# Edge messages of the first graph convolution kept in DRAM and loaded again in the second

## The chip, the cores and the metric

The kernel runs on one core of a Trainium2 chip. The core has five engines with an instruction stream each: TensorE (PE; its weight loads are shown as PEld), VectorE (DVE), ScalarE (ACT), GpSimd (POOL) and SyncE (SP). They share SBUF, and TensorE writes its results to PSUM. A name with a q behind it, as ACTq or SPq, stands for transfers that the engine issues. The metric is the device time of one execution in microseconds (us), as the median over the runs.

## The reference

Two graph networks follow each other on 12,500 nodes with 96 features and 412,500 edges (200,000 edges in both directions, and a loop at each node). The first network is two convolutions that use the same edge messages `e`. The second builds a message of both end nodes and of the edge's features, and normalises it over all edges. Cut to what matters here:

```python
def _gine_conv(x, src, dst, e, W1, b1, W2, b2):
    msg = relu(x[src] + e)
    agg = segment_sum(msg, dst, num_segments=x.shape[0])
    h = x + agg
    h = relu(h @ W1 + b1)
    return relu(h @ W2 + b2)

e = relu(edge_attr @ W_l0 + b_l0) @ W_l1 + b_l1
h = relu(_gine_conv(x, src, dst, e, W00, b00, W01, b01))
h = relu(_gine_conv(h, src, dst, e, W10, b10, W11, b11))
```

All of it is float32. `e` is the same array in both convolutions; only the rows `x[src]` differ.

## The kernel before

The kernel makes three passes over all edges, `edge_pass("conv0")`, `edge_pass("conv1", stats=True)` and `edge_pass("last")` (lines 1837 to 1841), and then `finish`, which computes the output rows. The edges are sorted by target node and cut into tiles of 128. A slab is 26 tiles; 124 slabs make the pass, four of them (V) an iteration, 31 iterations in all. A slab is worked in seven chunks, six of four tiles and one of two, so there are 28 chunks an iteration (Q) and 868 a pass.

The steps of a chunk are these. GpSimd gathers the source rows of each tile with one indirect DMA of 128 rows of 384 bytes (`gather`, line 264; its row numbers are a column of the SBUF tile `early_idx`), 3,224 in each pass. SP loads the edges' weights as rows (`load_rows`). TensorE multiplies them with the hidden weights (`hidden`, line 543), ScalarE applies the ReLU (`relu_hidden`, line 556), and TensorE multiplies again, in float32, into a PSUM bank `ps_pre` (line 1309): this is `e`. VectorE adds the gathered rows to it (`add_gathered`, line 641). ScalarE and VectorE then cut ReLU of the sum into three bf16 parts (lines 582, 589, 595, 600), and TensorE sums these over the edges of each target node with a one-hot matrix (`segment`, line 606; the matrix is built in line 1385). In conv1 a second hidden matmul and ReLU (`features`, `relu_features`) and statistics on VectorE (line 628) are added, which the third pass needs. Node stages, the dense layers on finished nodes, are interleaved with the chunks (`node_stages`).

Each engine's order is written out by `staged` (line 108): a plan is a list of steps with a lag in chunks. TensorE runs hidden rows at lag 0, `pre` at 1, the window's turn at 4 and the segment sum at 3; ScalarE the ReLUs at 0, the second part at 2 and the message's ReLU at 1; VectorE the third part at 3, the one-hot matrix and first subtraction at 2, the statistics at 0 and the add at 1. The banks of `ps_pre` are two, and so are those of the hidden tiles.

GpSimd's loop is `gpsimd_windows`. Before a chunk's gathers it waits until the add of the same chunk one iteration earlier has freed the buffer, and for the row numbers. Before the first and third gather of a chunk it also waits on TensorE, in conv0 from the fourth iteration on (`NEAR = 3`), in the other passes from the start:

```python
if i == 0:
    sem, count = "seg", Q * k + q - 4 - (6 if opening(k) else 0)
elif i == 2:
    sem, count = "pre", Q * k + q - 1 - (4 if opening(k) else 0)
```

So it runs at most some five chunks ahead of the segment sums. VectorE's add in turn waits for the gathers of its chunk (`add_rows`):

```python
v.wait_ge(s[f"got{j}{g}"], 16 * (t1 - t0) * (k + 1))
add_gathered(v, j, q, q % 2, Q * k + q)
```

## Time and profile before

| what | value |
| --- | --- |
| time, median of 3 runs | 12,209.71 us (12,207.5 to 12,210.12) |
| span of the profiled execution | 14,691.4 us |
| mean granted clock of TensorE in it | 0.667 |
| gathers issued by GpSimd | 9,672 |
| DMA traffic in it | 647.55 MB, mean 44 GB/s |

The profiled execution is one run under the profiler. Its span, from the first to the last instruction, is 14,691.4 us and the only time of its own that is known; it is longer than the timed median by 2,481.7 us. In the rows of a timeline the first number is the start in us from the span's start, the second the length, then come engine, line, operation, written tile and read tiles; brackets hold the idle time before it and what ended that. A group's row has the count, the busy time in us and the mean in ns, and behind the second bar the idle time ahead of the group.

### The profile page before, as it was taken

What the parts mean: (1) busy time and instruction counts of PE and PEld (TensorE: products, weight loads), DVE (VectorE), ACT (ScalarE), POOL (GpSimd) and SP (SyncE); (2) the same over time, 40 slices, a digit from 0 to 9 for tenths busy, and PEclk for the clock granted to TensorE, in tenths of its full rate; (3) what the DMA queues carried; (4) which work ended last, traced back from release to release, by engine and by line L of the source; (5) the groups of instructions that cost most, each with busy time, mean ns of one, the idle gap of its engine ahead of it and who ended that gap; (6) DMA issues with size and microseconds to landing.
All of it is one profiled execution on the core that took longest, in us unless ns stands there. A gap on an engine that the chain in (4) does not pass through costs nothing. (4 is left out here: it accounts for less than half of the span.)

```text
span 14691.4 us, 164775 instructions
## 1 busy us (share of the span) xinstructions
PE 9543.3 (65%) x34164; PEld 6790.2 (46%) x34164; DVE 7533.7 (51%) x15604; ACT 4925.7 (34%) x11020; POOL 9148.4 (62%) x9725
## 2 busy tenths in 40 slices
PE   3666666666666677777777777766555555555556
PEld 2544444444444444455555555544444444444444
DVE  3433434334333444455555555556666666666666
ACT  2322222222222333333333333333333333333333
POOL 6466666666666566666666666656666666666665
PEclk9999999999999655555555555555555555555555
DMA  3111111111111211122222222211122222212122
GB/s 80 32 40 40 40 41 40 41 40 40 41 40 40 54 42 43 43 47 45 46 46 46 47 46 45 47 43 41 42 45 43 44 43 44 44 44 44 43 44 47
DMA packets 580837, 647.55 MB, mean 44 GB/s; under 512 B 411208, under 2 KB 411689, under 8 KB 579722
## 3 DMA queue, kind: packets, MB, share of 16 engines
q0 software_dynamic: 309504, 476.02, 15.5%
q1 hardware_dynamic: 219142, 139.69, 3.9%
q10 hardware_dynamic: 51712, 27.54, 0.7%
q14 instruction: 432, 3.54, 0.1%
q8 instruction: 47, 0.77, 0.0%
HBM read 604.68 MB, written 39.43 MB: 44 GB/s over the span
## 5 line engine op out<-in xcount | busy, mean ns | idle before, releaser
L1309 PE MATMUL ps_pre<-w_e,conv_hid 97*128 97x96 f32 x12896 | 3268.4, 433 | 2144.1 <-DVE conv_part L600 1554.4
L1309 PEld LDWEIGHTS ps_pre<-w_e,conv_hid 97*128 97x128 f32 x12896 | 2873.9, 326 | 2886.6 <-issue 2393.8
L1309 PE MATMUL ps_pre<-last_w_q,last_hid 128*128 128x96 f32 x6448 | 1627.8, 432 | 1540.8 <-issue 935.3
L1309 PEld LDWEIGHTS ps_pre<-last_w_q,last_hid 128*128 128x128 f32 x6448 | 1440.1, 327 | 1928.3 <-issue 1605.6
L264 POOL DMA_INDIRECT early_got<-in_x_rows,early_idx x1612 | 1524.3, 946 | 960.5 <-issue 439.0
L264 POOL DMA_INDIRECT early_got<-h_rows,early_idx x1612 | 1520.8, 943 | 944.2 <-issue 478.3
L264 POOL DMA_INDIRECT early_got<-p_rows,early_idx x1612 | 1520.4, 943 | 926.6 <-issue 463.3
L264 POOL DMA_INDIRECT last_got<-p_rows,early_idx x1612 | 1520.8, 943 | 905.0 <-issue 430.5
L264 POOL DMA_INDIRECT conv_got<-h_rows,early_idx x1612 | 1520.8, 943 | 884.0 <-issue 435.6
L264 POOL DMA_INDIRECT conv_got<-in_x_rows,early_idx x1612 | 1520.7, 943 | 853.1 <-issue 447.1
L582 ACT ACTIVATE conv_part<-ps_pre 128x384 bf16<-128x384 f32 x1736 | 816.0, 470 | 3676.9 <-DVE ps_pre L641 2405.4
L606 PE MATMUL ps_win<-conv_part,conv_hot 128*112 128x288 bf16 x6448 | 1904.0, 445 | 0.6 <-DVE conv_part L600 0.5
L556 ACT ACTIVATE conv_hid<-ps_hid 96x512 f32<-96x512 f32 x1736 | 972.8, 560 | 2311.5 <-remote 1488.0
L641 DVE TENSOR_TENSOR ps_pre<-ps_pre,early_got 128x384 f32<-128x384 f32 x1302 | 697.2, 536 | 1982.9 <-remote 697.7
L1385 DVE TENSOR_TENSOR conv_hot<-ps_own,rel 128x448 bf16<-128x448 f32 x1736 | 1016.2, 585 | 1082.3 <-remote 359.4
L543 PE MATMUL ps_hid<-conv_row,w_hid 12*96 12x512 bf16 x1736 | 1084.7, 625 | 545.4 <-issue 343.6
L606 PEld LDWEIGHTS ps_win<-conv_part,conv_hot 128*112 128x112 bf16 x6448 | 1290.7, 214 | 78.0 <-DVE conv_part L600 2.5
L641 DVE TENSOR_TENSOR ps_pre<-ps_pre,conv_got 128x384 f32<-128x384 f32 x868 | 466.5, 537 | 1469.3 <-remote 715.4
L628 DVE BATCH_NORM_STATS2 conv_parts<-conv_feat 96x6 f32<-96x512 f32 x868 | 563.8, 649 | 782.4 <-issue 460.0
L606 PE MATMUL ps_win<-last_part,last_hot 128*112 128x291 bf16 x3224 | 964.0, 450 | 0.6 <-DVE last_part L600 0.5
L595 ACT CAST conv_part<-ps_pre 128x384 bf16<-128x384 f32 x1736 | 787.7, 454 | 469.8 <-DVE ps_pre L589 269.7
L600 DVE TENSOR_TENSOR conv_part<-ps_pre,conv_part 128x384 bf16<-128x384 f32 x1736 | 905.0, 521 | 77.7 <-issue 65.4
(255 smaller groups left out, 10572.7 us busy)
## 6 DMA issues: line engine op xcount, KB each, us to landing
conv_row<-ea_parts SPq DMA_DIRECT2D x372, 84.5 KB
last_row<-ea_parts SPq DMA_DIRECT2D x372, 84.5 KB
early_got<-in_x_rows,early_idx POOLq DMA_INDIRECT x1612
conv_got<-in_x_rows,early_idx POOLq DMA_INDIRECT x1612
early_got<-h_rows,early_idx POOLq DMA_INDIRECT x1612
conv_got<-h_rows,early_idx POOLq DMA_INDIRECT x1612
early_got<-p_rows,early_idx POOLq DMA_INDIRECT x1612
last_got<-p_rows,early_idx POOLq DMA_INDIRECT x1612
```

The costliest lines, as they stand in the source:

```text
L264: gp.indirect_dma_start(to[:, t * C:(t + 1) * C], None, table, bass.IndirectOffsetOnAxis(index[:, t:t + 1], 0)).then_inc(sem, 16)
L543: pe.matmul(ps["hid"][0][0:HC, 0:nt * P], w_hid[:], row[r][AT:AT + K, t0 * P:(t0 + nt) * P], start=True, stop=True).then_inc(s["hid"], 1)
L556: act.activation(hid[b][0:C, 0:nt * P], ps["hid"][0][0:C, 0:nt * P], ACT.Relu).then_inc(s["rhid"], 1)
L582: act.activation(part_of(q, 0, nt)[:, :, 0:C], m3, ACT.Relu).then_inc(s["part0"], 1)
L595: act.copy(part_of(q, 1, nt)[:, :, 0:C], tiles_of(ps["pre"][b], nt, C)).then_inc(s["part1"], 1)
L600: v.tensor_tensor(part_of(q, 2, nt)[:, :, 0:C], tiles_of(ps["pre"][b], nt, C), part_of(q, 1, nt)[:, :, 0:C], ALU.subtract).then_inc(s["par ...
L606: return pe.matmul(bank[0:W, 0:3 * M].rearrange("p (i c) -> p i c", i=3), hot_b[:, t * W:(t + 1) * W], parts, start=start, stop=stop)
L628: v.bn_stats(parts[:, c * 6:(c + 1) * 6], feat[b][:, 0:nt * P]).then_inc(s["bn"], 1)
L641: v.tensor_tensor(at, at, got[j][:, t0 * C:(t0 + nt) * C], ALU.add).then_inc(s["add"], 1)
L1309: mm = pe.matmul(ps["pre"][q % 2][:, t * C:(t + 1) * C], hid[q % 2][0:P if last else C1, t * P:(t + 1) * P], w_q[j % U][:, c * C:(c + 1) * ...
L1385: v.tensor_tensor(hot[q % 2][:, 0:nt * W].rearrange("p (t w) -> p t w", w=W), iota[:, 0:W].unsqueeze(1).to_broadcast([P, nt, W]), rel[:, b ...
```

## The change

In conv0 ScalarE copies each chunk's `e` from PSUM to one of four ring slots in SBUF (`keep_messages`) and stores it to a DRAM tensor `e_rows` (`store_messages`, 192 KB for a chunk of four tiles); VectorE's add waits for the copy in place of the matmul. In conv1 the hidden matmul, its ReLU and the matmul into `ps_pre` are left out, and with them the loads of the weight rows and GpSimd's wait on `pre`. ScalarE loads the chunk into the ring (`load_messages`, lag 0), its other steps move back by two chunks (`SHIFT`), and VectorE adds the loaded message and the gathered rows, both in SBUF, into PSUM (`add_loaded`). The features' matmul gets two banks. The tail of `staged` runs the last node stages between the last chunks' steps instead of ahead of them. Waits at the end of conv0 and conv1 are added for the stores and the features' ReLU. The core of the diff:

```diff
+ER = 4
+USES = Q // ER
...
-    for place, stage in side:
-        if place >= half and start < iters:
-            stage((iters - start) * parts - 1)
-    for q in range(max(lag for lag, _ in plan)):
+    rest = [(place - half, stage) for place, stage in side if place >= half and start < iters]
+    for q in range(max([lag for lag, _ in plan] + [place + 1 for place, _ in rest])):
+        for place, stage in rest:
+            if place == q:
+                stage((iters - start) * parts - 1)
...
-                hid = [sb(f"{name}_hid{i}", [P, CH * P], F32, st) for i in range(2)]
+                if last:
+                    e_ring = None
+                elif stats:
+                    e_all = sb(f"{name}_e_all", [P, ER * CH * C], F32, st)
+                    e_ring = [e_all[:, i * CH * C:(i + 1) * CH * C] for i in range(ER)]
+                else:
+                    e_ring = [sb(f"{name}_e_ring{i}", [P, CH * C], F32, st) for i in range(ER)]
+                hid = ([e_all[:, i * CH * P:(i + 1) * CH * P] for i in range(2)] if stats else
+                       [sb(f"{name}_hid{i}", [P, CH * P], F32, st) for i in range(2)])
...
+                feat_banks = [ps["feat"][0], ps["hid"][0]] if stats else None
+                SHIFT = 2
...
-                def load_rows(sp, r, slab):
+                def load_rows(sp, r, slab, weights=True):
-                    for i in range(3):
+                    for i in range(3 if weights else 0):
...
-                    need(pe, s["rf"], n)
-                    pe.matmul(ps["feat"][0][0:C, 0:nt * P], w_hid1[0:KE, 0:C], srow[r][:, t0 * P:(t0 + nt) * P],
+                    need(pe, s["rf"], free)
+                    pe.matmul(feat_banks[b][0:C, 0:nt * P], w_hid1[0:KE, 0:C], srow[r][:, t0 * P:(t0 + nt) * P],
...
-                    act.activation(feat[b][:, 0:nt * P], ps["feat"][0][0:C, 0:nt * P], ACT.Relu).then_inc(s["rf"], 1)
+                    act.activation(feat[b][:, 0:nt * P], feat_banks[b][0:C, 0:nt * P], ACT.Relu).then_inc(s["rf"], 1)
+                def keep_messages(act, k, q, b, n):
+                    nt, slot = CHUNKS[q % NC_][1], q % ER
+                    act.wait_ge(s["pre"], n + 1)
+                    need(act, s[f"est{slot}"], 16 * (USES * k + q // ER))
+                    act.copy(e_ring[slot][:, 0:nt * C], ps["pre"][b][:, 0:nt * C]).then_inc(s["ecp"], 1)
+                def store_messages(act, k, q, n):
+                    j, _, t0, nt = chunk(q)
+                    slot = q % ER
+                    act.wait_ge(s["ecp"], n + 1)
+                    act.nop(nofuse=True)
+                    act.dma_start(e_rows[bass.ds(k * V + j, 1), :, t0 * C:(t0 + nt) * C].rearrange("s p c -> (s p) c"),
+                                  e_ring[slot][:, 0:nt * C]).then_inc(s[f"est{slot}"], 16)
+                def load_messages(act, k, q, n):
+                    j, _, t0, nt = chunk(q)
+                    slot = q % ER
+                    need(act, s["add"], n + 1 - ER)
+                    act.nop(nofuse=True)
+                    act.dma_start(e_ring[slot][:, 0:nt * C],
+                                  e_rows[bass.ds(k * V + j, 1), :, t0 * C:(t0 + nt) * C].rearrange("s p c -> (s p) c")
+                                  ).then_inc(s[f"eld{slot}"], 16)
...
-                def add_gathered(v, j, q, b, n):
+                def add_gathered(v, j, q, b, n, ready):
-                    v.wait_ge(s["pre"], n + 1)
+                    v.wait_ge(ready, n + 1)
+                def add_loaded(v, j, k, q, b, free):
+                    t0, nt = CHUNKS[q % NC_]
+                    slot = q % ER
+                    v.wait_ge(s[f"eld{slot}"], 16 * (USES * k + q // ER + 1))
+                    need(v, s["part2"], free)
+                    v.tensor_tensor(ps["pre"][b][:, 0:nt * C], e_ring[slot][:, 0:nt * C], got[j][:, t0 * C:(t0 + nt) * C],
+                                    ALU.add).then_inc(s["add"], 1)
...
+                    if stats:
+                        pe.wait_ge(s["rf"], ITERS * Q)
...
+                        for slot in range(ER):
+                            act.wait_ge(s[f"est{slot}"], 16 * USES * ITERS)
...
-                        free("hid", k, j)
-                        if stats:
-                            free("f", k, j)
-                        load_rows(sp, r, k * V + j)
+                        free("f" if stats else "hid", k, j)
+                        load_rows(sp, r, k * V + j, weights=not stats)
...
-                        elif i == 2:
+                        elif i == 2 and not stats:
...
-                            pe.wait_ge(s[f"row{r}"], ROWS * (turn(k, j) + 1))
-                        hidden(pe, r, q, Q * k + q)
+                            pe.wait_ge(s[f"srow{r}" if stats else f"row{r}"], (48 if stats else ROWS) * (turn(k, j) + 1))
-                            if c == 0:
-                                pe.wait_ge(s[f"srow{r}"], 48 * (turn(k, j) + 1))
+                        else:
+                            hidden(pe, r, q, Q * k + q)
...
-                    staged(pe, ITERS, Q, [(0, hidden_rows), (1, pre), (4, turn_window), (3, segment)],
+                    staged(pe, ITERS, Q, [(0, hidden_rows), *([] if stats else [(1, pre)]), (4, turn_window), (3, segment)],
-                    plan = [(0, lambda k, q: relu_hidden(act, q, q % 2, Q * k + q, left(k, q)))]
-                    if stats:
-                        plan += [(0, lambda k, q: relu_features(act, q, q % 2, Q * k + q, left(k, q)))]
-                    plan += [(2, lambda k, q: second_part(act, q, q % 2, Q * k + q)), (1, message)]
+                    hidden_part = lambda k, q: relu_hidden(act, q, q % 2, Q * k + q, left(k, q))
+                    second = lambda k, q: second_part(act, q, q % 2, Q * k + q)
-                        plan += [(1, lambda k, q: square_message(act, q, q % 2, Q * k + q, left(k, q)))]
+                        plan = [(0, hidden_part), (2, second), (1, message),
+                                (1, lambda k, q: square_message(act, q, q % 2, Q * k + q, left(k, q)))]
+                    elif stats:
+                        plan = [(0, lambda k, q: load_messages(act, k, q, Q * k + q)),
+                                (SHIFT, lambda k, q: relu_features(act, q, q % 2, Q * k + q, left(k, q))),
+                                (SHIFT + 2, second), (SHIFT + 1, message)]
+                    else:
+                        plan = [(0, hidden_part), (2, second),
+                                (1, lambda k, q: keep_messages(act, k, q, q % 2, Q * k + q)), (1, message),
+                                (2, lambda k, q: store_messages(act, k, q, Q * k + q))]
-                           start=START, side=node_stages(act))
+                           start=START, side=[(place + (SHIFT if stats else 0), stage) for place, stage in node_stages(act)])
...
-                        add_gathered(v, j, q, q % 2, Q * k + q)
+                        if stats:
+                            add_loaded(v, j, k, q, q % 2, left(k, q))
+                        else:
+                            add_gathered(v, j, q, q % 2, Q * k + q, s["pre" if last else "ecp"])
```

## Rows read from the trace of the kernel before

**Rows 1.** Profile page, busy time of each engine over the whole span.

```profile
PE 9543.3 (65%) x34164; PEld 6790.2 (46%) x34164; DVE 7533.7 (51%) x15604; ACT 4925.7 (34%) x11020; POOL 9148.4 (62%) x9725
```

**Rows 2.** Groups by line, first of six: count, busy us, mean ns, idle before.

```profile
L264 POOL DMA_INDIRECT early_got<-in_x_rows,early_idx x1612 | 1524.3, 946 | 960.5 <-issue 439.0 <-remote 320.4 <-PE ps_win L606 120.0
```

**Rows 3.** Timeline of GpSimd, first and last of 30 gathers: start us, us.

```profile
105.29 0.94 POOL L264 DMA_INDIRECT conv_got<-in_x_rows,early_idx  x1 [0.31 <-issue]
...
141.48 0.95 POOL L264 DMA_INDIRECT early_got<-in_x_rows,early_idx  x1 [0.30 <-issue]
```

**Rows 4.** Timeline of GpSimd, first and last gather of each pass.

```profile
2.76 1.14 POOL L264 DMA_INDIRECT early_got<-in_x_rows,early_idx  x1 [2.33 <-DMA early_idx<-in_src_t]
...
4858.11 0.94 POOL L264 DMA_INDIRECT conv_got<-in_x_rows,early_idx  x1 [0.30 <-issue]
4879.71 0.94 POOL L264 DMA_INDIRECT early_got<-h_rows,early_idx  x1 [20.65 <-issue]
...
9727.86 0.94 POOL L264 DMA_INDIRECT conv_got<-h_rows,early_idx  x1 [0.30 <-issue]
...
9770.50 0.95 POOL L264 DMA_INDIRECT early_got<-p_rows,early_idx  x1 [23.62 <-issue]
...
14618.69 0.95 POOL L264 DMA_INDIRECT last_got<-p_rows,early_idx  x1 [0.30 <-issue]
```

**Rows 5.** Busy time in conv1 as a window: us, each engine, clock, DMA.

```profile
4879.70:9728.80 4849.10, 3574.11 (x12237) 2433.56 (x12237) 2490.81 (x5428) 1725.42 (x3786) 3041.53 (x3224) 0.50 0.20 46
```

**Rows 6.** Timelines around three gathers: VectorE operation and gather.

```profile
8184.38 0.35 DVE L918 TENSOR_TENSOR acc<-acc,nf_sq 128x192 f32<-128x192 f32 x1
...
8184.56 0.99 POOL L264 DMA_INDIRECT early_got<-h_rows,early_idx  x1 [0.30 <-issue]
...
14408.75 0.36 DVE L929 TENSOR_TENSOR nf_in<-nf_in,node_g 128x192 f32<-128x192 f32 x1
14408.94 0.98 POOL L264 DMA_INDIRECT last_got<-p_rows,early_idx  x1 [0.30 <-issue]
...
4950.44 0.57 DVE L641 TENSOR_TENSOR ps_pre<-ps_pre,early_got 128x384 f32<-128x384 f32 x1 [2.29 <-DMA conv_got<-in_x_rows,early_idx]
4950.52 0.95 POOL L264 DMA_INDIRECT early_got<-h_rows,early_idx  x1 [0.30 <-issue]
```

**Rows 7.** Timeline of GpSimd, a gather in conv0.

```profile
2003.66 0.94 POOL L264 DMA_INDIRECT early_got<-in_x_rows,early_idx  x1 [0.30 <-issue]
```

**Rows 8.** Windows behind that gather; the last column is GB/s.

```profile
2005.30:2005.81 0.51, 0.00 (x0) 0.00 (x0) 0.00 (x0) 0.00 (x0) 0.00 (x0) 1.00 0.45 96
2005.81:2006.40 0.59, 0.00 (x0) 0.00 (x0) 0.00 (x0) 0.00 (x0) 0.00 (x0) 1.00 0.00 0
```

**Rows 9.** Groups by line: a cast on ScalarE and the add on VectorE.

```profile
L595 ACT CAST conv_part<-ps_pre 128x384 bf16<-128x384 f32 x1736 | 787.7, 454 | 469.8 <-DVE ps_pre L589 269.7 <-issue 182.4
L641 DVE TENSOR_TENSOR ps_pre<-ps_pre,early_got 128x384 f32<-128x384 f32 x1302 | 697.2, 536 | 1982.9 <-remote 697.7 <-PE ps_pre L1309 414.6 <-DMA early_got<-h_rows,early_idx 329.5
```

**Rows 10.** Timeline of VectorE, the first add and two 28 chunks apart.

```profile
120.93 0.57 DVE L641 TENSOR_TENSOR ps_pre<-ps_pre,early_got 128x384 f32<-128x384 f32 x1 [1.30 <-PE ps_pre L1309]
...
461.32 0.57 DVE L641 TENSOR_TENSOR ps_pre<-ps_pre,early_got 128x384 f32<-128x384 f32 x1 [4.04 <-remote]
...
558.73 0.57 DVE L641 TENSOR_TENSOR ps_pre<-ps_pre,early_got 128x384 f32<-128x384 f32 x1 [1.77 <-PE ps_pre L1309]
```

**Rows 11.** Timeline of one chunk's cycle in conv0.

```profile
499.68 2.02 PE L1309 MATMUL ps_pre<-w_e,conv_hid 97*128 97x96 f32 x8
...
501.74 0.57 DVE L641 TENSOR_TENSOR ps_pre<-ps_pre,early_got 128x384 f32<-128x384 f32 x1 [1.12 <-PE ps_pre L1309]
502.22 0.55 DVE L600 TENSOR_TENSOR conv_part<-ps_pre,conv_part 128x384 bf16<-128x384 f32 x1
```

**Rows 12.** DMA issues: count, KB each, median us to landing.

```profile
h_rows<-conv_got SPq DMA_DIRECT2D x2, 192.0 KB, 2.2
```

**Rows 13.** Timeline of ScalarE's DMA issues, one store.

```profile
6366.09 0.39 ACTq L776 DMA_DIRECT2D p_rows<-pq_out  x1
```

More of the change, by code:

```diff
@@ L243, in gnn_kernel @@
         w_hid0_rows = nc.dram_tensor("w_hid0_rows", (KW, C), BF16, kind="Internal").ap()
+        e_rows = nc.dram_tensor("e_rows", (S, P, T * C), F32, kind="Internal").ap()
         near = nc.dram_tensor("near", (S, T * P), BF16, kind="Internal").ap()
@@ L475, in edge_pass @@
                     END = STEPS - inner_steps(N, NPAD, S)
-                    assert END % 2 == 0 and 2 * STEP <= 512
+                    assert END % 2 == 0 and 2 * STEP <= 512 and Q % ER == 0
                     def end_part(at, n, parts=P):
@@ L1535, in body @@
                                 v.wait_ge(s["qadd"], 2 * n + 2)
-                            add_gathered(v, 0, c, 0, n)
+                            add_gathered(v, 0, c, 0, n, s["pre"])
                             subtract_first(v, c, 0, n)
```

## The prediction

> **What bounds the kernel now.** I read the page's busy part first, then the groups by line, then GpSimd's timeline, and last the timeline around single gathers. On the page no engine is near full: TensorE is busy 65% of the span, GpSimd 62% [rows 1]. The groups by line show what GpSimd does: six groups of 1,612 row gathers, 9,672 in all, of about 0.94 us each [rows 2]. The timeline adds what the groups hide: gathers that wait for nothing still start a full period apart. From 105.29 to 141.48 there are 29 periods in 36.19 us, so one is 1.248 us: 0.94 us of instruction and 0.30 us of issue [rows 3]. All of them take 9,672 x 1.248 = 12,071 us. Around them lie 2.8 us before the first, a gap of 21.6 us (20.4 beyond one period) between conv0 and conv1, one of 42.6 (41.4 beyond) between conv1 and the last pass, and 72.7 (71.5 beyond) after the last start [rows 4]. The sum is 12,071 + 2.8 + 20.4 + 41.4 + 71.5 = 12,207 us.
>
> That is to be held against two times. The profiled execution's own span is 14,691.4 us, 2,484 more than the sum: in it GpSimd also stood waiting, for conv1 from 4879.71 to 9727.86, 4,848 us, where 3,223 periods need 4,022 [rows 4]. The timed median is 12,209.7, and the sum leaves 3 us of it over. So the timed runs have no room for GpSimd's waits: they are a bare sequence of gather issues, and the waits belong to the profiled execution. I make my sum on 12,210, by what lengthens or shortens GpSimd's sequence; a change of less than about 0.2% (24 us) can't be told from none.
>
> **What the change takes away in conv1.** The hidden matmul, its ReLU and the matmuls of the edge messages leave TensorE and ScalarE, 372 small loads leave SP, and GpSimd loses one wait on TensorE per chunk. All this is worth nothing as long as GpSimd sets the pace: in conv1 TensorE is busy 3,574 us [rows 5], 4.1 us for each of 868 chunks, while a chunk's share of gathers is 3,224 x 1.248 / 868 = 4.64 us. If it were not hidden, conv1 would have shown it in the timed sum, which has 3 us left. At the end of the pass, where GpSimd waits for the last chunks and node stages, a shorter chain and the interleaved tail can give a little: I take 3 us, between 0 and 8, less than a fifth of the 41.4 us gap.
>
> **What it adds in conv0.** One ScalarE copy of a chunk out of PSUM, like the cast of the same 384 columns at 0.45 us [rows 9], one store of 192 KB and its issue, like the 0.39 us of another store [rows 13]. A 192 KB transfer landed in 2.2 us [rows 12], under the 4.64 us of a chunk; ring slots come back after four chunks. In the steady state the copy is also hidden: it needs only TensorE's result, which is there before the chunk's gathers land. I cost store, load and their queueing behind ScalarE's work at nothing, because the 4.64 us of gather issue cover them; if that cover were gone, copy and issue would cost 0.85 us a chunk, 740 us.
>
> Where the cover is gone is conv0's start. Gathers run ahead there, and compute starts only at 120.93 with the first add [rows 10]. In a stretch in which no add waited for a gather 28 chunks took 558.73 - 461.32 = 97.4 us, 3.48 a chunk [rows 10]. GpSimd reaches its first close wait (gather 312) at 2.8 + 312 x 1.248 = 392 and needs chunk 80 summed: 120.9 + 80 x 3.48 + 4 = 403 by these rows, though the sum above leaves 3 us at most. The change puts the copy between matmuls and add. The cycle is matmuls 2.02, the add, and 0.48 later the last subtraction of the chunk before, 0.55, which releases the next matmuls: 499.68, 501.74, 502.22 [rows 11]. The copy adds its 0.45 us to this cycle, 36 us over 80 chunks. The bounds are 0, if the timed compute is ahead of GpSimd by that much, and 36; no row says which is nearer, and I take the middle, 18.
>
> **What it adds in conv1: an add with both inputs in SBUF.** The old add reads one input from PSUM [rows 9]. The new one reads the loaded message and the gathered row from SBUF, on the same VectorE, for about the same 0.54 us. What this does to GpSimd is not free, and the trace has the evidence. At 8184.38 VectorE ran a 0.35 us add of two SBUF tiles, until 8184.73; the gather that started at 8184.56 took 0.99 us in place of 0.94. At 14408.75 a 0.36 us one held the gather of 14408.94 to 0.98 [rows 6]. Against these stands the old add: at 4950.44 it ran until 4951.01 across the start of the gather at 4950.52, which took 0.95 [rows 6]. So the operation with one PSUM input leaves the gather alone, and that with two SBUF inputs lengthens it by about what remains of the operation 0.13 us after the gather's start: 8184.73 - 8184.69 = 0.04, and the gather gained 0.05. I read it so: the gather takes its 128 indices from SBUF about 0.13 us after it starts, and an operation that is running then holds this back to its end.
>
> Here the Trainium skill bears on it: "SBUF — State Buffer", section "Who interferes with whom", says that a VectorE instruction with two SBUF inputs contends with a GpSimd instruction that reads SBUF, and that the loser is blocked outright; by that rule the change has a price, and these rows agree. The same section infers that such an add leaves descriptor generation alone, by which the term would be zero; the 0.99 us gather speaks against it.
>
> How often does it hit? Where GpSimd binds, the add waits for its chunk's last gather, so both are locked in phase. The packets of the gather that started at 2003.66 [rows 7] moved from 2005.30 to 2005.81 [rows 8], 1.64 to 2.15 us after it. A matmul's end released an add in 0.04 us (501.70 to 501.74 [rows 11]); from that I estimate 0.1 for a transfer's, and the add starts 2.25 us after its chunk's last gather. The second gather after it starts at 2 x 1.248 = 2.50 and wants its indices at 2.62. The add, 0.56 us long, ends at 2.81. So about 0.2 us is lost per chunk. If the add starts before 2.05 it loses nothing, if at 2.50 it loses 0.45, if later than 2.62 nothing. Of seven chunks a slab, six have four tiles; the seventh, with two tiles, has an add that comes late behind the one before and a shorter run, and I give it nothing. 124 x 6 = 744 chunks x 0.2 = 149 us, bounds 0 and 744 x 0.45 = 335. I take 149, since the landing, from which it comes, is measured, and the release would have to be 0.2 to 0.4 us off to leave the window.
>
> **Sum:** 12,210 + 149 + 18 - 3 = 12,374 us, 1.3% slower.
>
> **The rivals.**
> A, the forecast: the add is locked onto the index read. 12,300 to 12,470.
> B, the add mostly misses the read. If landing times wander by more than the 0.57 us window, an add is as likely at any point of 1.25 us: 0.45 of them run at the read, and lose half of the 0.56 us, 0.13 us a chunk or 94 us; with a start later than the read in most chunks it is 5 to 45 us. With the start's 0 to 18 us this gives 12,215 to 12,300. For it: a profiled landing that is 0.4 us later steps out of the window. Against it: two shown pairs obey the same rule, so a hit is costly whenever it comes.
> C, no cost: an add whose output is PSUM holds the port differently from those of [rows 6], which write SBUF, and the start is hidden. 12,200 to 12,225, not slower. For it: nothing in the trace has two SBUF inputs and a PSUM output.
> D, the other side: faster. If the timed runs do wait for TensorE in conv1, removing most of its work gives the wait back. The sum would allow it if a gather outside the profile took less than 1.248 us: with 0.03 less, 3,224 x 0.03 = 97 us of conv1 would be waits, and the time 12,110. It decides where a chunk of conv1 needs longer on TensorE than its gathers. For it: in the profile GpSimd does wait in conv1, 4,848 - 4,022 = 826 us [rows 4]. Against it: the 4.1 us.
> E, worse: some 158 MB (124 x 26 tiles of 128 x 384 B) go out and as many come back, and gathers land so late that GpSimd's close waits bind; or the add is held at the upper bound of 335 us and the start at its 36. 12,470 to 12,600. Against it: 158 MB over conv0's 4,022 us is 39 GB/s, while one 192 KB landing in 2.2 us is 89.
>
> **How the numbers follow.** A 0.54, B 0.28, C 0.09, D 0.04, E 0.05. The predicted time is A's, 12,375. The range 12,222 to 12,470 leaves out D, E and nearly all of C, together 0.17. Slower by over 24 us (above 12,234) are A, E and most of B: 0.54 + 0.05 + 0.21 = 0.80. Within 24 us: C and 0.07 of B, with 0.01 of D, 0.17. Faster: 0.03.
>
> **What would show it.** The two groups of gathers from h_rows should have a mean above 943 ns, up to some 990 (149 us over 3,224 is 46 ns), while those of conv0 and the last pass stay; single gathers of 1.1 to 1.4 us should start just behind the start of a new add. In the profiled execution the waits of GpSimd spread the phases, so fewer hits show there than in timed runs. The hidden matmuls and their ReLU are gone from conv1, TensorE's busy share in conv1 falls well under half, and the span may even shrink while the timed median grows. The prediction is wrong if gathers in conv1 stay at 943 ns and the time still rises, if the time rises by conv0 alone, or if the time falls.

## The result and the profile after

The changed kernel takes 12,325.5 us (median of 4 runs, 12,319.9 to 12,328.6) against 12,209.9 before, a ratio of 1.0095 with a 95% interval of 1.008 to 1.0109: 116 us slower. The forecast was 12,375 with a range of 12,222 to 12,470. The profiled execution of the kernel before, on which the prediction rests, was 2,482 us longer than the timed runs for a reason that no run shows; profiled once more below, the kernel took 12,210.3 us.

The page after, its span and busy part:

```profile
span 12322.1 us, 154514 instructions
PE 7644.3 (62%) x26848; PEld 5237.7 (43%) x26848; DVE 7429.8 (60%) x15604; ACT 4917.9 (40%) x11020; POOL 9189.2 (75%) x9725
```

TensorE lost 1,899 us of busy time against [rows 1] (1,863 against the second profile of the kernel before), and no engine that sets the time gained by it. GpSimd issues the same gathers and was busy 41 us longer (36 against the second profile). The first and last gather of each pass, on GpSimd's timeline after:

```profile
2.81 1.14 POOL L268 DMA_INDIRECT early_got<-in_x_rows,early_idx  x1 [2.38 <-DMA early_idx<-in_src_t]
...
4108.69 0.94 POOL L268 DMA_INDIRECT conv_got<-in_x_rows,early_idx  x1 [0.30 <-issue]
4130.49 0.94 POOL L268 DMA_INDIRECT early_got<-h_rows,early_idx  x1 [20.87 <-issue]
...
8190.75 0.94 POOL L268 DMA_INDIRECT conv_got<-h_rows,early_idx  x1 [0.30 <-issue]
...
8227.27 0.95 POOL L268 DMA_INDIRECT early_got<-p_rows,early_idx  x1 [23.44 <-issue]
...
12252.67 0.95 POOL L268 DMA_INDIRECT last_got<-p_rows,early_idx  x1 [0.31 <-issue]
```

Against 3,223 bare periods of 1.248 us, 4,022.3 us, conv0 is over by 4108.69 - 2.81 - 4,022.3 = 83.6 us, conv1 by 38.0 and the last pass by 3.1. So the loss lies in conv0 and conv1, and the greater part in conv0, in which the change adds only a copy and a store for each chunk. The two parts look different in the profile. The groups by line (count, busy us, mean ns, idle before) show conv1's:

```profile
L268 POOL DMA_INDIRECT early_got<-h_rows,early_idx x1612 | 1539.7, 955 | 511.9 <-issue 443.3 <-PE ps_win L646 61.9 <-DVE ps_pre L688 6.7
L268 POOL DMA_INDIRECT conv_got<-h_rows,early_idx x1612 | 1539.2, 955 | 491.3 <-issue 429.7 <-PE ps_win L646 54.5 <-DVE ps_pre L688 7.0
```

The 3,224 gathers are longer by 11.5 ns each on average, 37 us together, and idle time there is 0.3 us a gather, the bare issue. In conv0 the gathers keep their length and GpSimd waits. The timeline shows where: at the start of the fourth iteration, and once in most iterations later (2.31 us in the row shown, of which 0.30 are the issue):

```profile
394.81 0.94 POOL L268 DMA_INDIRECT conv_got<-in_x_rows,early_idx  x1 [0.30 <-issue]
423.79 0.94 POOL L268 DMA_INDIRECT early_got<-in_x_rows,early_idx  x1 [28.04 <-PE ps_win L646]
...
436.67 0.94 POOL L268 DMA_INDIRECT early_got<-in_x_rows,early_idx  x1 [5.43 <-PE ps_pre L1358]
...
2012.80 0.94 POOL L268 DMA_INDIRECT early_got<-in_x_rows,early_idx  x1 [2.31 <-PE ps_pre L1358]
```

The wait at 2012.80 stands ahead of the third gather of an iteration's second chunk, and comes in 25 iterations, the fifth to eighth and the eleventh to thirty-first, with 1.5 to 2.1 us beyond the issue. What is late there is read backwards on the timeline of the same stretch:

```profile
2002.78 0.49 ACT L622 ACTIVATE conv_part<-ps_pre 128x384 bf16<-128x384 f32 x1 [1.95 <-DVE ps_pre L681]
2002.96 0.34 ACTq L591 DMA_DIRECT2D e_rows<-conv_e_ring  x1
...
2006.59 0.51 ACT L1287 COPY ps_e<-conv_e_f 128x416 f32<-128x416 f32 x1 [3.31 <-issue]
...
2007.22 0.59 DVE L1296 CAST conv_e_p<-ps_e 128x416 bf16<-128x416 f32 x1 [4.47 <-ACT ps_e L1287]
...
2010.25 0.55 DVE L640 TENSOR_TENSOR conv_part<-ps_pre,conv_part 128x384 bf16<-128x384 f32 x1
...
2010.85 1.17 PE L1358 MATMUL ps_pre<-w_e,conv_hid 97*128 97x96 f32 x4 [8.99 <-DVE conv_part L640]
```

TensorE waited for VectorE, which waited 4.47 us for ScalarE's first step of the iteration, and ScalarE began it 3.31 us after the last step of the iteration before, with nothing to wait for: it was jumping back to the head of its loop. The code of ScalarE's pass is written out for the first iteration and has loops for iterations 2 to 8, 9, and 10 to 31, so iterations 2, 9 and 10 are reached without a jump back. In 9 and 10 the idle time is short and the same gather does not wait, though copies and stores are in place (iteration 9):

```profile
1086.20 0.51 ACT L1287 COPY ps_e<-conv_e_f 128x416 f32<-128x416 f32 x1 [0.32 <-issue]
...
1093.36 0.95 POOL L268 DMA_INDIRECT early_got<-in_x_rows,early_idx  x1 [0.31 <-issue]
```

### The profile page after: what moved, and what is told of

It is laid out like the page before. It is cut to its first block and busy times, and to the rows that moved or that the text cites. A ratio compares the mean times of both kernels' runs of the same rounds, so it can differ in the third digit from the quotient of the medians.

```text
span 12322.1 us, 154514 instructions
## 1 busy us (share of the span) xinstructions
PE 7644.3 (62%) x26848; PEld 5237.7 (43%) x26848; DVE 7429.8 (60%) x15604; ACT 4917.9 (40%) x11020; POOL 9189.2 (75%) x9725
## 5 line engine op out<-in xcount | busy, mean ns | idle before, releaser
L646 PE MATMUL ps_win<-conv_part,conv_hot 128*112 128x288 bf16 x6448 | 1938.2, 451 | 1800.3 <-DVE conv_part L640 1799.7
L1358 PE MATMUL ps_pre<-w_e,conv_hid 97*128 97x96 f32 x6448 | 1630.6, 433 | 936.7 <-DVE conv_part L640 923.7
L646 PEld LDWEIGHTS ps_win<-conv_part,conv_hot 128*112 128x112 bf16 x6448 | 1206.8, 209 | 2223.5 <-DVE conv_part L640 2127.9
L1358 PEld LDWEIGHTS ps_pre<-w_e,conv_hid 97*128 97x128 f32 x6448 | 1440.9, 328 | 1317.6 <-issue 1039.0
L681 DVE TENSOR_TENSOR ps_pre<-ps_pre,early_got 128x384 f32<-128x384 f32 x868 | 466.1, 537 | 1285.1 <-DMA early_got<-in_x_rows,early_idx 488.0
L635 ACT CAST last_part<-ps_pre 128x384 bf16<-128x384 f32 x868 | 397.9, 458 | 1306.9 <-DVE ps_pre L629 1306.1
L629 DVE SCALAR_TENSOR_TENSOR ps_pre<-ps_pre,conv_part 128x384 f32<-128x384 f32 x1736 | 911.5, 525 | 0.1
L681 DVE TENSOR_TENSOR ps_pre<-ps_pre,conv_got 128x384 f32<-128x384 f32 x434 | 233.4, 538 | 1075.7 <-DMA conv_got<-in_x_rows,early_idx 830.5
L620 ACT ACTIVATE last_msg<-ps_pre 128x384 f32<-128x384 f32 x868 | 406.4, 468 | 878.8 <-DVE ps_pre L681 875.8
```

Of the source, the lines that this page charges most:

```text
L620: act.activation(tiles_of(msg[b], nt, C), m3, ACT.Relu).then_inc(s["msg"], 1)
L629: v.scalar_tensor_tensor(out=m3, in0=m3, scalar=0.0, in1=part_of(q, 0, nt)[:, :, 0:C], op0=ALU.max, op1=ALU.subtract).then_inc(s["rem"], 1)
L635: act.copy(part_of(q, 1, nt)[:, :, 0:C], tiles_of(ps["pre"][b], nt, C)).then_inc(s["part1"], 1)
L646: return pe.matmul(bank[0:W, 0:3 * M].rearrange("p (i c) -> p i c", i=3), hot_b[:, t * W:(t + 1) * W], parts, start=start, stop=stop)
L681: v.tensor_tensor(at, at, got[j][:, t0 * C:(t0 + nt) * C], ALU.add).then_inc(s["add"], 1)
L1358: mm = pe.matmul(ps["pre"][q % 2][:, t * C:(t + 1) * C], hid[q % 2][0:P if last else C1, t * P:(t + 1) * P], w_q[j % U][:, c * C:(c + 1) * ...
```

## The experiments

The kernel before, profiled again, unchanged.

> The kernel before, unchanged, profiled once more. My theory, that timed runs are a bare sequence of gather issues, expects a span near 12,208 us instead of 14,691, with conv0, conv1 and the last pass each within 5 us of 3,223 x 1.248 = 4,022 us between first and last gather, and at most 3 us of waiting on GpSimd at the start of the fourth iteration of conv0. The rival, that the long profiled span is the kernel's own under the profiler, expects 14,700 again.

It took 12,210.3 us of span. Its timeline of GpSimd at the first gather, at the first close wait (a wait on TensorE, from the fourth iteration on), and at the ends of the passes:

```profile
2.74 1.14 POOL L264 DMA_INDIRECT early_got<-in_x_rows,early_idx  x1 [2.30 <-DMA early_idx<-in_src_t]
...
397.29 0.94 POOL L264 DMA_INDIRECT conv_got<-in_x_rows,early_idx  x1 [0.30 <-issue]
399.14 0.94 POOL L264 DMA_INDIRECT early_got<-in_x_rows,early_idx  x1 [0.91 <-PE ps_win L606]
...
4034.20 0.94 POOL L264 DMA_INDIRECT conv_got<-in_x_rows,early_idx  x1 [0.30 <-issue]
4055.23 0.94 POOL L264 DMA_INDIRECT early_got<-h_rows,early_idx  x1 [20.09 <-issue]
...
8078.98 0.94 POOL L264 DMA_INDIRECT conv_got<-h_rows,early_idx  x1 [0.30 <-issue]
...
8114.60 0.95 POOL L264 DMA_INDIRECT early_got<-p_rows,early_idx  x1 [22.43 <-issue]
```

Conv0 is 9 us over the bare periods (4034.20 less the first gather's start at 2.74; under 5 were expected), conv1 1.4. So the kernel before is bound by the issue of gathers, as its timed runs are, and the waits of [rows 4] belonged to that one execution. The gap between conv1 and the last pass is 35.6 us here, not 42.6. All later runs are held against this one. In the table, "over" is worked out as above from each run's first and last gathers, and the medians are to be held against 12,209.8 to 12,211.7 for the kernel before, timed beside them.

| run | conv0 over | conv1 over | median us |
| --- | --- | --- | --- |
| before, again | 9 | 1 | 12,212.1 (one run) |
| changed | 84 | 38 | 12,325.5 |
| conv1, one SBUF input | 87 | 5 | 12,293.1 |
| conv1, late add | 89 | 86 | 12,375.4 |
| conv1, late add, one SBUF input | 85 | 3 | 12,292.5 |
| conv1, small delay | 87 | 23 | 12,312.7 |
| conv0, store by SP | 34 | 31 | 12,266.5 |
| conv0, no pre wait | 45 | 33 | 12,277.9 |
| conv0, close waits later | 48 | 27 | 12,281.4 |
| before, six waits a chunk | 18 | 3 | 12,220.6 |
| before, twelve waits a chunk | 52 | 2 | 12,255.9 |
| three remedies | 9 | 4 | 12,216.8 |

**Conv1: is it the two SBUF inputs?** ScalarE puts the loaded message into PSUM, and the add is in place again:

```diff
-                    v.tensor_tensor(ps["pre"][b][:, 0:nt * C], e_ring[slot][:, 0:nt * C], got[j][:, t0 * C:(t0 + nt) * C],
+                    at = ps["pre"][b][:, 0:nt * C]
+                    v.tensor_tensor(at, at, got[j][:, t0 * C:(t0 + nt) * C], ALU.add).then_inc(s["add"], 1)
+                def put_loaded(act, k, q, b, free):
...
+                    act.copy(ps["pre"][b][:, 0:nt * C], e_ring[slot][:, 0:nt * C]).then_inc(s["put"], 1)
```

> Conv1 of the changed kernel, except that ScalarE first copies the loaded message from the ring into the PSUM bank and VectorE then adds the gathered rows in place, so that the add has one SBUF input as before. If the two SBUF inputs cost the 38 us by which conv1's gathers run over 4,022 us, those 38 us go (over by less than 5, gathers of h_rows back at 943 to 945 ns), and the time is about 12,288. The rival, that the loads' traffic or another wait lengthens the gathers, keeps the gathers at 955 ns and the time at 12,325; if the ScalarE copy is itself on the path, the time is above 12,325.

The groups by line of this run:

```profile
L268 POOL DMA_INDIRECT early_got<-h_rows,early_idx x1612 | 1523.0, 945 | 511.4 <-issue 442.6 <-PE ps_win L646 62.8 <-DVE ps_pre L688 6.1
L268 POOL DMA_INDIRECT conv_got<-h_rows,early_idx x1612 | 1522.9, 945 | 491.3 <-issue 430.4 <-PE ps_win L646 54.3 <-DVE ps_pre L688 6.7
```

The gathers are back at 945 ns and the time falls by 32 us, with the loads and one more ScalarE copy a chunk in place. The adds come as close to the gathers as before: 74 of them began 0.04 to 0.2 us before a gather, and none held it up. So the loss of conv1 is the add's second SBUF input.

**Conv1: why 38 us and not 149?** The timeline of the changed kernel shows two chunks. In each the add belongs to the gather two before (4389.26 and 4422.09):

```profile
4389.26 0.94 POOL L268 DMA_INDIRECT conv_got<-h_rows,early_idx  x1 [0.30 <-PE ps_win L646]
...
4391.71 0.57 DVE L688 TENSOR_TENSOR ps_pre<-conv_e_all,conv_got 128x384 f32<-128x384 f32 x1 [1.78 <-DMA conv_got<-h_rows,early_idx]
4391.76 1.32 POOL L268 DMA_INDIRECT conv_got<-h_rows,early_idx  x1 [0.30 <-issue]
...
4422.09 0.94 POOL L268 DMA_INDIRECT early_got<-h_rows,early_idx  x1 [0.31 <-PE ps_win L646]
...
4424.58 0.60 DVE L688 TENSOR_TENSOR ps_pre<-conv_e_all,early_got 128x384 f32<-128x384 f32 x1 [1.56 <-DMA early_got<-h_rows,early_idx]
4424.59 0.94 POOL L268 DMA_INDIRECT early_got<-h_rows,early_idx  x1 [0.30 <-issue]
```

These two adds start 2.45 and 2.49 us after their last gather, on the very start of another one. At 4391.71 the add was 0.05 us ahead, and the gather took 1.32 us: it was held until 0.14 us before the add's end and then needed its usual time. At 4424.58 it was 0.01 ahead; the gather took 0.94, and the add 0.60 in place of 0.57. So it is a race, for one port as I read it, and either can win. Counted over all adds of conv1 in this trace: of 84 that began 0.04 to 0.2 us before a gather 77 held it up; of 279 that began less than 0.04 before it or up to 0.05 after it 11 did. That is also why it is 38 us: a third of the adds come a few hundredths too late to win, and many others fall between two gathers.

The two chunks shown are early ones. Of the 744 adds of four tiles a quarter start before 2.51 us, half before 2.62 and a quarter after 3.07; the 43 that start before 2.45 all hit. Of the 138 hits 51 are on the second gather after the add's own, and 79 on the third, nearly all by adds that start 3.2 to 3.7 us after their last gather.

"SBUF — State Buffer" in the Trainium skill, section "Who interferes with whom", says that the order of issue decides who blocks and that the other one is blocked fully. The held gathers agree; in the other direction the add lost 0.03 us beside a gather of 0.94, so what it waits for is a small part of the gather. No run here speaks for the section's inference that descriptor generation is spared.

If this is so, the loss follows the phase. Two idle copies (448 columns from PSUM each) put the add 1 us later, one of a single column 0.08 us:

```diff
+                            for late in idle:
+                                v.tensor_copy(late[:].rearrange("p (t w) -> p t w", w=W),
+                                              iota[:, 0:W].unsqueeze(1).to_broadcast([P, CH, W]))
                             add_loaded(v, j, k, q, q % 2, left(k, q))
```

```diff
+                            v.tensor_copy(idle[:, 0:1], iota[:, 0:1])
                             add_loaded(v, j, k, q, q % 2, left(k, q))
```

> The changed kernel, with two idle VectorE copies from PSUM (448 columns each, about 0.5 us apart) between the arrival of a chunk's gathers and the two-SBUF add in conv1. In the changed kernel the add starts 2.5 us after its chunk's last gather, which is the start of the second gather after it, and only adds that start over 0.04 us before that gather hold it up. If the phase decides, the add now starts near 3.5 us, 0.2 us ahead of the third gather at 3.74, and the chunks with four tiles lose about 0.2 us each, 620 of them 90 to 190 us: conv1's gathers run 120 to 220 us over 4,022 in place of 38, and the time is 12,400 to 12,510. The rival, that the loss is a matter of how long VectorE or the loads are busy, whatever the phase, keeps conv1 at some 40 us over and the time at 12,325 to 12,340.

> The same two idle copies on VectorE, with the message copied to PSUM by ScalarE and the add with one SBUF input. If the port is what the late add meets, nothing is lost here: conv1's gathers 3 to 8 us over 4,022, time 12,293 as without the idle copies. If the delay itself were the cost, conv1 would be as late as in the run with two SBUF inputs.

> The changed kernel with one VectorE copy of a single column ahead of each add of conv1, which puts the add off by some 0.08 us. From the rule that an add holds a gather up only if it starts more than 0.04 us before it, and then until 0.14 us before the add's end, the adds of the changed kernel's trace put off by 0.08 us would cost 18 us in place of 34: conv1's gathers run 20 to 25 us over 4,022 in place of 38, and the time is about 12,310, less than without the extra work. If the phase didn't matter, 12,325 or more.

With two SBUF inputs the late add makes conv1 86 us over and the time 12,375; with one SBUF input the same delay costs nothing (3 us over, 12,292.5). A chunk of the late run on the timeline:

```profile
4421.65 1.16 DVE L1455 CAST conv_idle<-ps_own 128x448 bf16<-128x448 f32 x2 [0.84 <-DMA early_got<-h_rows,early_idx]
...
4422.72 0.56 DVE L689 TENSOR_TENSOR ps_pre<-conv_e_all,early_got 128x384 f32<-128x384 f32 x1
4422.98 1.11 POOL L268 DMA_INDIRECT early_got<-h_rows,early_idx  x1 [0.30 <-issue]
```

The direction is as expected, the size not: 120 to 220 us were, since I had the adds of all four-tile chunks at 3.5 us. With the extra work VectorE itself is late in many chunks, the adds spread from 3.44 us upward, and a good half misses the race. The small delay, worked out with the rule from the changed kernel's trace, came out as expected: 23 us over (20 to 25), 12,312.7, so one more instruction a chunk makes the kernel some 13 us faster. Its mark is in the hits: 51 on the second gather after the add's own in the changed kernel, none in this one. The loss by itself is a weaker sign, since conv1 is 27 to 33 us over in the three kernels below that change conv0 alone, with 17 to 28 such hits.

**Conv0: the jump, the copy or the wait?** Three kernels take one of them out; the wait is GpSimd's on `pre` ahead of a chunk's third gather. The stores go to SP, which shortens ScalarE's loop and keeps the copies:

```diff
-                                (1, lambda k, q: keep_messages(act, k, q, q % 2, Q * k + q)), (1, message),
-                                (2, lambda k, q: store_messages(act, k, q, Q * k + q))]
+                                (1, lambda k, q: keep_messages(act, k, q, q % 2, Q * k + q)), (1, message)]
...
+                            if split_edges and not (opening(k) and j == 0):
+                                store_slab(k if j else k - 1, j - 1 if j else V - 1)
```

> The stores of conv0 are issued by SP, not by ScalarE; the copies stay. ScalarE's loop in conv0 shrinks from about 365 to about 250 instructions. Theory one: ScalarE's jump back, 2.9 us in the changed kernel against 0.24 before, makes GpSimd wait 1.85 us once in each of 27 iterations; with the shorter loop the jump costs 0.3 us, this wait goes, conv0 loses some 50 us and perhaps 8 of the 33 us at its start: 12,265 to 12,280. Theory two: the copy between matmul and add makes the wait; then it stays and the time is 12,320 or more.

Or the wait is left out:

```diff
-                        elif i == 2 and not stats:
+                        elif i == 2 and last:
```

> GpSimd's wait on pre ahead of a chunk's third gather is left out in conv0 too; all else as in the changed kernel. The once-an-iteration wait of 1.85 us (27 times, 50 us) and some 5 us at the start hang on this wait alone, since the segment sums it would meet next have several us to spare: conv0 about 28 us over 4,022 in place of 84, time about 12,270. The rival, that compute itself is late there, moves the wait to the segment sums or to the buffers and leaves 12,320.

Or the close waits come three iterations later:

```diff
-                NEAR = 3
+                NEAR = 6
```

> The changed kernel with GpSimd's close waits in conv0 from the seventh iteration in place of the fourth. If the start's 33 us are the longer cycle of the first 80 chunks met by the first close wait, they go, as compute has caught up by then; the once-an-iteration waits stay in 24 iterations, 44 us: conv0 about 50 us over 4,022 in place of 84, time about 12,292. The rival, that the start's cost is only put off to the seventh iteration or to the buffers, leaves 12,320.

With the stores on SP conv0 is 34 us over and the time 12,266.5. The idle time ahead of ScalarE's first step of an iteration, by line, in the changed kernel, and below it in this run:

```profile
L1287 ACT COPY ps_e<-conv_e_f 128x416 f32<-128x416 f32 x31 | 15.8, 509 | 111.5 <-issue 86.0 <-DMA conv_e_f<-in_ea_nat 25.5
```

```profile
L1295 ACT COPY ps_e<-conv_e_f 128x416 f32<-128x416 f32 x31 | 15.8, 510 | 25.6 <-DMA conv_e_f<-in_ea_nat 25.6
```

The 86 us, 85 of them ahead of the 27 first steps that a jump back leads to (2.8 to 3.5 us each), are gone, and with them the once-an-iteration waits; of the start's waits 21 us (of 28) stay, and 2 (of 5). A new wait of 4.5 us at the head of the second iteration is among the 34. Without the pre wait conv0 is 45 us over, more than the 28 expected: most of the 50 us passed through that wait, and some 8 came back in the next one, on the segment sums. With NEAR at 6 the start goes and 23 waits of 1.6 to 2.2 us stay: 48 us over, 12,281.4. The start was not put off to a later wait.

With the stores on SP the jump and ScalarE's store issues went together. So the kernel before got waits on ScalarE that are met at once, six and then twelve a chunk, and no copy or store:

```diff
+                        def idle(k, q):
+                            for _ in range(6):
+                                act.wait_ge(s["ecopy"], 1)
+                                act.nop(nofuse=True)
+                        plan += [(1, idle)]
```

> The kernel before, with six waits a chunk on ScalarE in conv0 that are met at once, so that its loop has about 365 instructions as in the changed kernel, and no copy or store. ScalarE's jump should take 2.7 to 3.2 us in place of 0.24. Theory one, the jump alone makes GpSimd wait once an iteration: conv0 loses another 25 to 50 us, time 12,235 to 12,260. Theory two, only the jump and the copy together use up the slack: conv0 loses at most 10 us, time 12,208 to 12,222.

> The kernel before with twelve met waits a chunk on ScalarE in conv0, so that its loop has some 530 instructions, and no copy or store. In the run with six the jump was long, 2.4 us, in the fourth to eighth iteration alone, and there GpSimd waited 1.0 to 1.1 us each time. If this is the jump's doing, it is long in all iterations now, GpSimd waits some 1.0 us in 27 of them, conv0 is 30 to 40 us over 4,022, and the time 12,235 to 12,245. If those waits had another cause, conv0 stays at 18 us over and the time at 12,221.

Six did not settle it as planned: the time, 12,220.6, lies in the second theory's band, but most jumps stayed short, and over the whole pass the idle time ahead of the first steps is 20 us in place of 86. The jumps are long in the loop of iterations 2 to 8, of 343 instructions counted in the trace, and short in that of iterations 10 to 31, of 365. But this is a comparison within one run. Where the jump is long, GpSimd waits (ScalarE and GpSimd on the timeline), and where it is short, it does not:

```profile
536.58 0.51 ACT L1237 COPY ps_e<-conv_e_f 128x416 f32<-128x416 f32 x1 [2.43 <-issue]
...
542.79 0.94 POOL L264 DMA_INDIRECT early_got<-in_x_rows,early_idx  x1 [1.32 <-PE ps_pre L1309]
...
1966.83 0.51 ACT L1237 COPY ps_e<-conv_e_f 128x416 f32<-128x416 f32 x1 [0.26 <-issue]
...
1974.17 0.94 POOL L264 DMA_INDIRECT early_got<-in_x_rows,early_idx  x1 [0.31 <-issue]
```

After the eighth iteration no gather waits. With twelve all 27 jumps are long (83 us with the three steps that are reached without one), and GpSimd waits in the fourth iteration and after each later jump; in iterations 9 and 10 it does not:

```profile
1975.75 0.51 ACT L1237 COPY ps_e<-conv_e_f 128x416 f32<-128x416 f32 x1 [3.09 <-issue]
...
1981.96 0.94 POOL L264 DMA_INDIRECT early_got<-in_x_rows,early_idx  x1 [2.11 <-PE ps_pre L1309]
```

Conv0 is 52 us over and the time 12,255.9, 44 us above before, more than expected (30 to 40 over): 1.3 to 1.8 us a wait. So the jump alone does it, and the copy alone, with a short jump, costs nothing in the steady state. At the first close wait it is the other way round: 0.3 us with the long jump and no copy, 21 with the copy and the short jump.

**All costs out**: one SBUF input, stores on SP, NEAR 6, by the three diffs above.

> The change with all three costs taken out: the add of conv1 with one SBUF input, the stores of conv0 issued by SP, and GpSimd's close waits in conv0 only from the seventh iteration (NEAR 6 in place of 3), by which compute should have caught up (164 chunks at 3.9 us from 121 us, 760, against gather 624 at 782). If these are all there are, each pass is within 10 us of 4,022 and the time is 12,208 to 12,218, no faster than the kernel before, since the gather issue alone sets it. The rival, another cost of the stored messages, leaves 12,230 or more.

12,216.8 us, a ratio of 1.0005 (0.9996 to 1.0014); each pass is within 9 us of the bare periods. The 6.5 us above the kernel before are inside the interval, though the fastest of 11 runs (12,214.5) is above the slowest of 21 of the kernel before (12,213.2). So some 6 us of the stored messages' cost may be left, and nothing is won. No variant came out below the kernel before.

## Why the prediction was right

**The bound** was read rightly: GpSimd's gather issue alone. The sum of [rows 2 to 4] gave 12,207, and the second profile 12,210.3 with hardly a wait. That the sum came within 3 us was luck in part: its gaps behind conv1 and at the end were 10 us longer than in the second profile (42.6 against 35.6, 72.7 against 69.4), and the three passes, taken as bare, run 14 us over. What conv1 was spared was worth nothing, as forecast: TensorE was busy there for 1,694 us in place of 3,563.

**The pass end** was taken at -3 us and is +0.9 (36.5 against 35.6), inside the spread of the gap in the other runs (35.6 to 38.8). The 41.4 us of the prediction came from the first profile, which had this gap 7 us too long.

**Conv0's start** was taken at 18 us, the middle of 0 and 36. The first close wait opens at 423.79 after, at 399.14 before: 24.7 us, 0.31 a chunk over 80 chunks; with the wait behind it (5.13 us against 1.39) it is 28. That is inside the bounds, and nearer to the upper one.

**Conv0's steady state** is the step that failed. "I cost store, load and their queueing behind ScalarE's work at nothing, because the 4.64 us of gather issue cover them" holds for the work: no other wait of the steady state is left once the jump is short. It left out that the copy's and above all the store's instructions lengthen ScalarE's loop, from 197 to 365 instructions counted between two jumps in the traces, and that the jump back then leaves ScalarE idle for 2.8 to 3.5 us. No chunk's cover is there at this place: VectorE's first step of the iteration needs ScalarE's, and its third part, the next matmuls and GpSimd's wait hang on it. That is about 46 us. In the traces loops of 175 to 253 instructions jump back in 0.2 to 0.3 us from the branch to the next instruction, and those of 511 and 533 in 2.4 to 2.7; of those of 343 and 365 all are long in the changed kernel, and with six waits a chunk the first is long and the second short. "Runtime: NRT & Kernel Launch" in the Trainium skill, section "Instruction fetch mechanics", has the rule: most engines hold two blocks of 256 instructions, and a jump to outside of them has to fetch. The shortest and the longest of these loops agree, and so can those between, if their places against the blocks differ; that was not tried by itself, so why the jump is long stays open.

**The port** was forecast at 149 us and cost 36.6. The mechanism was right, that a running add with two SBUF inputs holds the gather back to its end; its phase lock was right only in part, and the term was mis-sized. Two numbers in it were off, which a race of this kind does not forgive. The release was taken as 0.1 us, from a matmul's; the packets did end some 2.2 us after the gather's start, as taken, but the first quarter of the four-tile adds starts at 2.4 to 2.5 us in place of 2.25, and the others later. And the gather needs the port at its start, not 0.13 us behind it; the 0.13 is what it saves after a blocked start. So instead of losing 0.2 us in every four-tile chunk, about 1 chunk in 6 (138 of 868, counted in the trace) loses up to 0.4, half of them over 0.25.

So 12,325 lies in the range, and in A's, by luck: two errors of opposite sign, port 112 us too high, conv0 56 too low. About two thirds of the rise came from conv0, to which the forecast gave 18 of 164 us. Of the rivals, B's mechanism, that the adds mostly miss, is what happened in conv1, and its 5 to 45 us for adds that mostly start too late hold the measured 36.6; its sum, without the jump, ended at 12,300. The signs named in advance came true for conv1: a mean of 955 ns there, 943 to 946 in the other passes, single gathers of 1.1 to 1.4 us. C and D are excluded by the one-input run and by the second profile, and E by the time.

## What to carry to other kernels

Where GpSimd's gather issue sets the time, as here, look at each VectorE operation with two SBUF inputs: the add of this kernel took from the issue when it started just ahead of a gather, and waiting for the gathers brought many adds near that phase. An input in PSUM, here by one ScalarE copy that cost nothing, ended it. Before a step is costed at nothing because its duration is covered, count the instructions that it adds to an engine's loop body, and see what hangs on the first step after the jump. And a profiled span that is far from the timed median should be profiled again before its gaps are used as terms.

## What the runs showed of the hardware that was not expected

A loop's jump back on ScalarE left it idle for 0.26 us or for 2.4, in one kernel (six waits a chunk), for loops of 365 and 343 instructions; in the changed kernel loops of these lengths left it idle for 2.8 to 3.5. The race between the add and the gather turns within a few hundredths of a microsecond, and the loser waits in either direction: 0.38 us for the gather shown, 0.03 for the add. One more VectorE instruction a chunk, which puts the add off by 0.08 us, made a kernel 13 us faster.
